# Circular-correlation stage of a two-layer graph kernel: 64-column transforms, edge spectra left in PSUM, and edges that arrive transposed

### What is the reference?

```python
def ccorr(a, b):
    return irfft(conj(rfft(a)) * rfft(b), n=256)           # along the features

# first layer: x = layernorm(x + segment_max(relu(...)))
loop_msg = ccorr(x, loop_rel) @ w_loop
msg = ccorr(x[src], edge_attr) @ w_in                      # 25000 edges: the stage that is changed
agg = segment_sum(msg, dst) * deg_isqrt
h = agg + w_bias + loop_msg
h = batchnorm(h) * bn_gamma + bn_beta
x = layernorm(x + tanh(h))
```

### What does the change do?

Edges come from the host already transposed (`edge_t`, 256 x 25000), so that TensorE's transposition of them, ScalarE's copy of their upper half and VectorE's two folds of them go; GpSimd does the folds from SBUF. Each transform of 128 columns becomes two of 64 columns, one for each parity, that write partitions 0 to 63 and 64 to 127 of the same PSUM bank, so that the cosines of both parities stand in one bank and the sines in the next. ScalarE copies the node spectrum in one instruction of 1024 columns and the edge spectrum not at all: VectorE multiplies out of PSUM and back into it, and the scan reads PSUM. The split of the sums in two fp32r parts is gone; the message product is 8 float32 matmuls in place of 24 in fp32r. The pipeline has lags of 0 to 3 instead of 0 to 6, and `keeps` is loaded by SyncE. Left out of the diff below are the semaphores and a branch for unsorted lists, which builds the same transposed table on the chip.

```diff
...
-        w_msg = [sb(f"w_msg{k}", [P, C, D], F32R, at=early) for k in range(2)]
+        w_msg = sb("w_msg", [P, C, D], at=early)
...
-            es = sb("b_es_sb", [P, 4, J, D], at=mem)
+            es = sb("b_es_sb", [P, 4, C, TILE], at=mem)
             upper_x = sb("upper_x", [P, TILE], at=mem)
-            upper_e = sb("upper_e", [P, TILE], at=mem)
             fold_x = sb("fold_x", [P, 2, 2, TILE], at=mem)
             fold_e = sb("fold_e", [P, 2, 2, TILE], at=mem)
             fx = sb("fx", [P, 2, 2, TILE], at=mem)
-            fe = sb("fe", [P, 2, 2, TILE], at=mem)
-            prod = sb("prod", [P, 2, 4, TILE], at=mem)
-            z = sb("z", [P, 2, C, TILE], at=mem)
+            by_cos = sb("by_cos", [P, 2, TILE], at=mem)
             zs = sb("zs", [P, 2, C, TILE], at=mem)
-            zp = [sb(f"zs{k}", [P, 2, C, TILE], F32R, at=mem) for k in range(2)]
             keeps = sb("keeps", [P, 4, TILE], BF16, at=mem)
             rows = sb("b_rows_sb", [P, 4, J, D], at=mem)
             ps_x = ps("b_ps_x", [P, C, TILE], mem)
-            ps_e = ps("b_ps_e", [P, C, TILE], mem)
-            ps_f = ps("b_ps_f", [P, 2, TILE], mem)
+            ps_fx = ps("b_ps_fx", [P, 2, TILE], mem)
+            ps_z = ps("b_ps_z", [P, 2, TILE], mem)
             ps_m = ps("ps_m", [P, J, D], mem)
 
             @block.gpsimd
             def _(pool):
                 b_x1 = nc.gpsimd.to_reg(N - 1)
-                b_edge = nc.gpsimd.to_reg(E - 1)
 
                 def gather_nodes(w):
                     need(pool, b_xt, w.t - 3)
                     gather(x1, b_x1, xs, src_cols, w, b_xs)
 
-                def gather_both(w):
-                    gather_nodes(w)
-                    need(pool, b_et, w.t - 3)
-                    gather(edge_attr, b_edge, es, edge_cols, w, b_es)
-
-                def combine(w):
-                    s = w.slot(2)
-                    pool.wait_ge(b_prod, w.t + 1)
-                    need(pool, b_sc, (w.t - 1) * C)
+                def fold_edges(w):
+                    landed(pool, b_es, w)
+                    need(pool, b_fe, (w.t - 1) * 2)
                     for m, sign in ((0, ALU.add), (1, ALU.subtract)):
-                        nc.gpsimd.tensor_tensor(out=z[:, s, m, :], in0=prod[:, s, 2 * m, :],
-                                                in1=prod[:, s, 2 * m + 1, :], op=sign).then_inc(b_z, 1)
-
-
-                with pool.If(pool.value_load(unsorted[0:1, 0:1]) > 0):
-                    unrolled(ET, [(6, combine), (0, gather_both)])
-                with pool.Else():
-                    unrolled(ET, [(6, combine), (0, gather_nodes)])
+                        nc.gpsimd.tensor_tensor(out=fold_e[:, w.slot(2), m, :], in0=es[:, w.slot(4), 0, :],
+                                                in1=es[:, w.slot(4), 1, :], op=sign).then_inc(b_ef, 1)
+
+                unrolled(ET, [(0, gather_nodes), (1, fold_edges)])
 
             @block.sync
             def _(sp):
-                def load_edges(w):
-
-                    need(sp, b_et, w.t - 3)
-                    for j in range(J):
-                        n = max(1, min(P, E - ((ET - 1) * TILE + j * P))) if w.last else P
-                        at = min(E - 1, w.t * TILE + j * P) if w.last else w.t * TILE + j * P
-                        sp.dma_start(es[0:n, w.slot(4), j, :], edge_attr[ds(at, n), :]).then_inc(b_es[w.slot(4)], 16)
-
-                with sp.If(sp.value_load(unsorted[0:1, 0:1]) < 1):
-                    pipelined(sp, ET, [(0, load_edges)])
+                def load_edges(table, width):
+                    view = table.rearrange("(c p) e -> p c e", p=P)
+
+                    def load(w):
+                        n = width - (ET - 1) * TILE if w.last else TILE
+                        need(sp, b_sc, (w.t - 3) * C)
+                        sp.dma_start(keeps[:, w.slot(4), :], keep_row[ds(w.t * TILE, TILE)].partition_broadcast(P)
+                                     ).then_inc(b_kp[w.slot(4)], 16)
+                        need(sp, b_ef, (w.t - 3) * 2)
+                        sp.sem_inc(carrier, 1)
+                        sp.dma_start(es[:, w.slot(4), :, 0:n], view[:, :, ds(w.t * TILE, n)]
+                                     ).then_inc(b_es[w.slot(4)], 16)
+                    return load
+
+                with sp.If(sp.value_load(unsorted[0:1, 0:1]) > 0):
+                    pipelined(sp, ET, [(0, load_edges(sorted_t, EP))])
+                with sp.Else():
+                    pipelined(sp, ET, [(0, load_edges(edge_t, E))])
 
             @block.tensor
             def _(pe):
...
                         mm = transpose_rows(xs[:, w.slot(4), :, :], ps_x, 1 - c, P)
                     mm.then_inc(b_xt, 1)
 
-                def turn_e(w):
-                    landed(pe, b_es, w, J)
-                    need(pe, b_ef, w.t)
-                    for c in range(C):
-                        mm = transpose_rows(es[:, w.slot(4), :, :], ps_e, 1 - c, P)
-                    mm.then_inc(b_et, 1)
-
+                def transform(dest, folded, of):
+                    for parity in range(2):
+                        mm = nc.tensor.matmul(dest[parity * H:(parity + 1) * H, of, :],
+                                              dft_sb[:, parity, of * H:(of + 1) * H], folded[:, parity, :],
+                                              start=True, stop=True)
+                    return mm
 
                 def dft_x(w):
                     pe.wait_ge(b_xf, w.t + 1)
-                    for m in range(2):
-                        need(pe, b_fec, w.t * 2 + m - 1)
-                        nc.tensor.matmul(ps_f[:, m, :], dft_sb[:, m, :], fold_x[:, w.slot(2), m, :],
-                                         start=True, stop=True).then_inc(b_fx, 1)
+                    need(pe, b_fxc, w.t)
+                    for of in range(2):
+                        mm = transform(ps_fx, fold_x[:, w.slot(2), :, :], of)
+                    mm.then_inc(b_fx, 1)
 
                 def dft_e(w):
-                    pe.wait_ge(b_ef, w.t + 1)
-                    for m in range(2):
-                        pe.wait_ge(b_fxc, w.t * 2 + m + 1)
-                        nc.tensor.matmul(ps_f[:, m, :], dft_sb[:, m, :], fold_e[:, w.slot(2), m, :],
-                                         start=True, stop=True).then_inc(b_fe, 1)
+                    pe.wait_ge(b_ef, (w.t + 1) * 2)
+                    for of in range(2):
+                        need(pe, b_sc, (w.t - 1) * C + of + 1)
+                        transform(ps_z, fold_e[:, w.slot(2), :, :], of).then_inc(b_fe, 1)
 
                 def message(w):
                     if w.base is None and w.k == 0:
-                        pe.wait_ge(b_ws, 4)
+                        pe.wait_ge(b_ws, 3)
                     need(pe, b_rows, w.t * 2)
-                    pe.wait_ge(b_zl, (w.t + 1) * C)
+                    pe.wait_ge(b_sc, (w.t + 1) * C)
                     for j in range(J):
-                        for k, (kw, kz) in enumerate(PRODUCTS):
-                            for c in range(C):
-                                mm = nc.tensor.matmul(ps_m[:, j, :], zp[kz][:, w.slot(2), c, j * P:(j + 1) * P],
-                                                      w_msg[kw][:, c, :], start=(k + c == 0),
-                                                      stop=(k == 2 and c == C - 1))
+                        for c in range(C):
+                            mm = nc.tensor.matmul(ps_m[:, j, :], zs[:, w.slot(2), c, j * P:(j + 1) * P],
+                                                  w_msg[:, c, :], start=(c == 0), stop=(c == C - 1))
                     mm.then_inc(b_msg, 1)
 
-                pipelined(pe, ET, [(0, turn_x), (1, dft_x), (0, turn_e), (5, message), (1, dft_e)])
+                pipelined(pe, ET, [(1, dft_x), (0, turn_x), (1, dft_e), (2, message)])
 
             @block.scalar
             def _(act):
-                def upper_half(w, source, turned, dest, folded, done):
-                    act.wait_ge(turned, w.t + 1)
-                    need(act, folded, w.t)
-                    nc.scalar.activation(dest[:, :], source[:, 1, :], ACT.Copy).then_inc(done, 1)
-
                 def upper_of_x(w):
-                    upper_half(w, ps_x, b_xt, upper_x, b_xf, b_xh)
-
-                def upper_of_e(w):
-                    upper_half(w, ps_e, b_et, upper_e, b_ef, b_eh)
-
-                def spectrum(w, transformed, dest, done):
-
+                    act.wait_ge(b_xt, w.t + 1)
+                    need(act, b_xf, w.t)
+                    nc.scalar.activation(upper_x[:, :], ps_x[:, 1, :], ACT.Copy).then_inc(b_xh, 1)
+
+                def spectrum_x(w):
                     need(act, b_prod, w.t - 1)
-                    for m in range(2):
-                        act.wait_ge(transformed, w.t * 2 + m + 1)
-                        for part_of in range(2):
-                            a = nc.scalar.activation(dest[m * H:(m + 1) * H, w.slot(2), part_of, :],
```

(137 more changed lines are left out.)

### What does the profiler show before the change?

How to read it: one execution, slowest core, us unless ns; L and a number is a source line. 1 busy time by engine, 2 the same in 40 slices (tenths; PEclk the granted TensorE clock), 3 DMA queues, 4 the chain that set the end, 5 groups by cost and what they waited for, 6 DMA issues and landing times. The chain is left out here.

```text
span 2297.0 us, 39054 instructions
## 1 busy us (share of the span) xinstructions
PE 1833.9 (80%) x9826; PEld 1458.1 (63%) x9826; DVE 1852.4 (81%) x4282; ACT 1551.4 (68%) x2749; POOL 1562.3 (68%) x1477
## 2 busy tenths in 40 slices
PE   3999978988889886889999986898998995555553
PEld 3777766776677674566666655777777774444443
DVE  4999977777777775899999996667666666888887
ACT  2566646777777774888888873444444445999998
POOL 4777737777777775888888855777777773333333
PEclk9999989999999997999999988999999998555555
DMA  2666656777777665555555525766665655999997
GB/s 83 196 209 208 207 193 201 243 219 217 219 210 226 197 211 178 167 181 181 183 181 181 179 85 204 231 210 216 211 203 192 208 194 197 402 403 402 401 400 310
DMA packets 210847, 513.53 MB, mean 224 GB/s; under 512 B 44776, under 2 KB 94126, under 8 KB 210796
## 3 DMA queue, kind: packets, MB, share of 16 engines
q1 hardware_dynamic: 92072, 225.96, 30.9%
q10 hardware_dynamic: 62276, 199.50, 22.4%
q0 software_dynamic: 56448, 87.51, 13.7%
HBM read 387.04 MB, written 192.50 MB: 252 GB/s over the span
## 5 line engine op out<-in xcount | busy, mean ns | idle before, releaser
L447 POOL DMA_INDIRECT mg<-max_rows,ptr x392 | 428.0, 1092 | 151.2 <-issue 114.3
L447 POOL DMA_INDIRECT ag<-agg_rows,ptr x392 | 392.9, 1002 | 136.7 <-issue 114.6
L804 PE MATMUL p_ps_a<-w_dst,p_xt_sb 128*128 128x256 f32 x1568 | 383.6, 401 | 68.2 <-ACT p_xt_sb L823 68.2
L804 PEld LDWEIGHTS p_ps_a<-w_dst,p_xt_sb 128*128 128x128 f32 x1568 | 307.7, 201 | 119.4 <-ACT p_xt_sb L823 69.1
L1234 PE MATMUL q_ps_h<-q_xt,w_h 128*128 128x512 f32 x1176 | 324.8, 412 | 54.1 <-DVE an L1315 53.7
L481 PE MATMUL ps_y<-ident,th 128*128 128x128 f32 (+1 forms) x784 | 189.4, 422 | 167.2 <-ACT th L1397 134.2
L447 POOL DMA_INDIRECT b_xs_sb<-x,src_cols x196 | 271.7, 1386 | 72.2 <-issue 65.5
L481 PEld LDWEIGHTS ps_y<-ident,th 128*128 128x128 f32 (+1 forms) x784 | 151.5, 220 | 204.9 <-DVE r_res L1444 180.7
L1234 PEld LDWEIGHTS q_ps_h<-q_xt,w_h 128*128 128x128 f32 x1176 | 209.0, 191 | 102.2 <-issue 66.5
L447 POOL DMA_INDIRECT xs<-in_x,src_cols x196 | 220.0, 1123 | 59.7 <-issue 59.4
L1264 ACT ACTIVATE hs<-q_ps_h,wb_col 128x512 f32<-128x512 f32 (+1 forms) x148 | 101.5, 686 | 211.5 <-PE q_ps_h L1237 211.5
(11 more groups left out here) (148 smaller groups left out, 4185.2 us busy)
## 6 DMA issues: line engine op xcount, KB each, us to landing
x_ring<-x SPq DMA_DIRECT2D x194, 512.0 KB, 6.2
p_x<-in_x SPq DMA_DIRECT2D x97, 512.0 KB, 4.5
x<-yo ACTq DMA_DIRECT2D x97, 512.0 KB
out<-r_yo ACTq DMA_DIRECT2D x97, 512.0 KB, 6.5
h_t<-hs ACTq DMA_DIRECT2D x73, 512.0 KB, 3.0
ht<-h_t SPq DMA_DIRECT2D x73, 512.0 KB, 7.1
max_rows<-rows ACTq DMA_DIRECT2D x49, 512.0 KB, 3.1
agg_rows<-b_rows_sb ACTq DMA_DIRECT2D x49, 512.0 KB, 2.6
```

Of the source, the lines that this page charges most:

```text
L447: nc.gpsimd.indirect_dma_start(out=dest[:, w.slot(4), j, :], out_offset=None, in_=table, in_offset=bass.IndirectOffsetOnAxis(ap=cols[:, w. ...
L804: mm = nc.tensor.matmul(ps_a[0:n, w.slot(2), j, :], xt[:, w.slot(2), c, j * P:j * P + n], w_dst[:, c, :], start=(c == 0), stop=(c == C - 1))
```

### How long did it take before?

| | before |
|---|---|
| median of 3 runs | 2308.69 us (2307.03 to 2311.48) |
| profiled execution, own time | 2298.97 us |
| span of its profile | 2297.0 us |
| mean granted TensorE clock | 0.89 |
| busy: PE / DVE / ACT / POOL | 80% / 81% / 68% / 68% |

### What did the forecast say?

VectorE was taken to bound the stage at 9.46 us per tile, then TensorE at about 8.95 us. Savings of 25 us over 49 tiles and 5 us at the ends gave 2308.7 - 30 = 2279 us, range 2238 to 2320 us.

### Did it help?

New time over old: 0.9738, so faster.

| | before | after |
|---|---|---|
| median | 2307.86 us (2304.83 to 2311.48, 4 runs) | 2245.18 us (2244.15 to 2249.25, 4 runs) |
| ratio to before | | 0.9738, 95% interval 0.9720 to 0.9755 |
| span of the profile | 2297.0 us | 2243.8 us |
| mean granted clock | 0.89 | 0.892 |

The kernel is 62.7 us faster; the forecast was 29 us, with 2238 to 2320 us. The direction and the range held, the gain was more than twice the size.

What follows compares the result with a forecast made beforehand.

Steps and rivals of the forecast that it cites:

- VectorE bounds the kernel before: In the stage before the change, VectorE was taken as busy all the time and setting 9.46 us per tile.
- the stall goes: VectorE's first product, 1.6 us, was read as stalled beside GpSimd's combine; this was expected to disappear.
- VectorE's new sum: VectorE's work per tile after the change was put at some 7.6 us.
- TensorE takes over: TensorE was to replace VectorE as the stage's limit, at about 8.95 us per tile.
- TensorE's sum: TensorE's work per tile: 1.04 + 2.1 + 2.1 + 3.9 = 9.1 us, slightly less with records overlapping, about 8.95 us.
- The transforms: On TensorE, consecutive 64-column halves writing different partitions were expected to overlap in part, 2.1 us for each transform.
- The message: The message product on TensorE was to go from 3.15 us to 16 records at 0.245 us, 3.9 us.
- the case that came: If halves overlap perfectly on TensorE, GpSimd or VectorE sets about 8.3 us per tile, time about 2250 us; no separate chance.
- GpSimd's load: GpSimd was to exchange two combines for two folds of the same size, keeping 8.3 us per tile plus issue.
- the ends: The shallower pipeline, lag 3 instead of 6, was to save perhaps 5 us at the stage's ends.
- The sum: Total gain: 0.5 us x 49 tiles = 25 us, plus perhaps 5 us at the pipeline's ends; other stages unchanged.

### Why the direction was right and the gain twice what was forecast

**The main cause.** In the kernel before, VectorE and GpSimd got in each other's way. VectorE paced the stage at 9.39 us per tile, and about 0.93 us of that was its first product, whose two inputs lay in SBUF, standing still beside GpSimd's combine. The kernel before with the combine left out ran at 8.40 us per tile, the pace of the changed kernel; the product fell from 1.6 to 0.68 us, and the stage shrank by 41.8 us of the 59.7 us that it gained with the whole change, though it held one pause of about 10 us. That run takes 2.5 us of work per tile off GpSimd as well, but in the kernel before with the combine only moved, 4 tiles behind the gathers in place of 6, the product took 0.68 us too, and the instructions that the combine then met grew instead. In the changed kernel no VectorE instruction of the loop reads two tiles from SBUF, one of them being always in PSUM, and VectorE's product of 512 columns takes 0.70 us during GpSimd's folds. Putting the edge spectrum back in SBUF stretched the two products by 1.0 us together, the folds from 2.50 to 3.47 us, and with the copy's 1.1 us of latency cost 71 us, more than the change had gained. The Trainium skill, "SBUF — State Buffer", section "Who interferes with whom", states that a VectorE instruction with two SBUF inputs contends with a GpSimd instruction that reads SBUF, and that one with at most one SBUF input does not, outside VectorE's 2-port performance modes. By that rule, the traces agree: 1.6 and 0.68 us for one product, 0.67 us for the folds from PSUM in the same microseconds.

**Right: VectorE bounds the kernel before, and the stall goes.** The forecast read the 1.6 us as a stall; it was one.

**Right: VectorE's new sum.** Forecast 7.6 us per tile; measured 88.8% of 8.41 us = 7.5 us, with the two products of 512 columns at 0.70 and 0.75 us.

**Right: TensorE takes over.** It is busy 100% of the stage, and doing the node transposition twice, which adds 0.88 us per tile to TensorE, lengthened the tile by 0.88 us.

**Wrong in size, and the step that failed: TensorE's sum.** The forecast had 8.95 us per tile, from 1.04 for the transposition, 2.1 for each transform and 3.9 for the message, less a little. Measured, start to start, 1.03 + 1.86 + 1.87 + 3.65 = 8.41 us. Two terms missed, by 0.47 and 0.25 us.

- The transforms: the forecast supposed, from no row, that the 64-column halves overlap only in part. They overlap fully: four halves take the 1.9 us that two matmuls of 128 columns took before. With all halves in the same 64 partitions a transform took 3.65 us; in another order, with neighbours in the same half, it kept its 1.94 us. The Trainium skill, "TensorE: Matmul & The Clock Gate", Part 3 on packing small matmuls, says that small outputs put at different column groups run at the same time, and has matmuls start strictly in program order; the concurrency agrees with the 1.94 and 3.65 us, but strict order would have made the reordered transforms longer, and they were not, so here the measurement decides.
- The message: its 0.245 us per record came from a float32 product in another stage, where the mean holds that stage's waits and slow starts; in a closed queue 16 records took 3.65 us, 0.228 each.

The forecast also named the case that came, perfect overlap and about 2250 us, but not by its own numbers: with 1.9 us for each transform its sum gives 1.04 + 1.9 + 1.9 + 3.9 = 8.74 us, above the 8.3 us of GpSimd or VectorE that it put there as the limit. That this case's time came so near to the measured one is luck; TensorE stayed the limit, at 8.41 us.

**Wrong, without effect on the time: GpSimd's load.** The forecast kept it at 8.3 us per tile. It fell to 77.5% of 8.41 us = 6.5 us, since a gather took 1.01 us where in the kernel before it had taken 1.45 us, both between 1000 and 1300 us of the span.

**Wrong in size: the ends.** The forecast gave the shallower pipeline 5 us. The first message comes 28.3 us behind the first gather instead of 45.8, which is 17.5 us earlier; the kernel before made up some 6 us of it at its end, where its last three tiles took 5.7 to 7.0 us each. Left are about 12 us. That this follows from the lags is argued from the order of work, not shown: the one attempt at it, the combine two tiles nearer, brought the first message no earlier and collided with the low parts and scans.

**The sum.** Forecast 25 us from the pace (9.46 - 8.95 = 0.51 us for each of 49 tiles) and 5 us from the ends. Measured, counted in the same way, (9.39 - 8.41) x 49 = 48 us from the pace, and so 12 us from the ends, 59.7 us for the stage and 62.7 us between the medians. The mechanism was right; TensorE's new sum, 0.54 us too long per tile, accounts for 26 us of what was missed, and the ends for 7; the pace of the kernel before, read 0.07 us too slow, took 3 us back.

**Where the rest of the removed work went.** VectorE also lost its low parts and edge folds, and TensorE the edge transposition. None of it bought pace beyond what the end of the stall allowed: with the combine alone gone TensorE was at 99%, VectorE at 100%, and a tile took 8.40 us, and with the whole change it takes 8.41 us. Start to start, the message in float32 takes 3.65 us where it took 2.92 us in the kernel without the combine, and that fills nearly all of the 0.79 us that the edge transposition took there. Putting the work of one transposition back into the changed kernel cost about 43 us, so within the new design that part is needed; the parts were not each tried alone on the kernel before.

### What carries over to other kernels?

A VectorE instruction that is much longer than others of its shape is to be laid beside GpSimd's timeline before it is priced: if it ends one unhindered duration behind GpSimd's, as here (0.56 us behind), try one operand in PSUM; here that took the product from 1.6 to 0.70 us. Moving GpSimd's work in time was not enough here: it then met other instructions, and the kernel got 78 us slower. Price a TensorE queue that will be full by start-to-start distances in a packed stretch, not by a group's busy time over a stage with waits.

### What did the runs show of the hardware that was not expected?

- Float32 matmuls of 64 columns that write different halves of the PSUM partitions overlap completely even where neighbours in the queue write the same half: 1.94 us for four of 512 columns in both orders, 3.65 us when all four write one half. The records start in pairs, 0.43 us from pair to pair, or singly, 0.43 us apart.
- VectorE's scan stalls like its products: 1.91 us beside GpSimd's combine, 1.27 us without, its inputs a bfloat16 and a float32 tile in SBUF. In the changed kernel, where its float32 input lies in PSUM, it takes 1.27 us.
- Gathers issued by GpSimd were slowed as well. In the kernel before one took 1.39 us on average, in the kernel after 1.01. In the kernel before without the combine the mean was 1.83 us, and single ones took over 5 us while VectorE went through products, low parts and scans in a row (which of these slows a gather was not separated):

```profile
1154.82 5.51 POOL L447 DMA_INDIRECT b_xs_sb<-x,src_cols  x1 [0.30 <-issue]
...
1157.03 1.30 DVE L487 TENSOR_TENSOR zs<-zs 128x512 fp32r<-128x512 f32 x2
...
1158.24 2.46 DVE L1136 TENSOR_TENSOR_SCAN zs<-keeps,zs,prod 128x512 f32<-128x512 bf16 x2
```
